# A selective-scan language-model tower: the u * D term is added at the start of each pair's sum instead of after its sixth unit

## The chip, the cores and the metric

The kernel runs on one core of a Trainium2 chip. The metric is device time in microseconds (us) of one execution, as the median of several runs. The engines are TensorE (PE in the profile; its weight loads are PEld), VectorE (DVE), ScalarE (ACT), GpSimd (POOL) and the queue of SyncE (SP), which issues most DMAs. Each runs its own list of instructions in order and waits on semaphores that the others raise.

## The reference, cut to what matters

Token embeddings with a spectral feature go through a layer norm and a bidirectional selective-scan block, then a low-rank linear layer, attention and a quantised MLP. The change lies in the selective-scan block. For each direction:

```
x_dbl = einsum('bld,ed->ble', u, xproj_w)            # u: 2 x 1024 x 512
dt = softplus(einsum(x_dbl[..., :16], dt_w) + dt_b)
dA = exp(dt[..., None] * A)                          # 16 states
dBu = dt[..., None] * Bm[:, :, None, :] * u[..., None]
h = dA_t * h + dBu_t                                 # scan over 1024 tokens
y = einsum('bdn,bn->bd', h, C_t)                     # sum over the 16 states
y = (y + u * D) * silu(z)
out = einsum('bld,ed->ble', y, out_w)
```

The sum over 16 states and the term u * D are what the change touches.

## The kernel before

The scan block is cut into NCH = 8 **chunks** c of 512 tokens: two sequences, two directions, two halves. The 512 channels of a chunk are MI = 4 blocks of 128, taken as two **pairs**. For each pair the 16 states are worked one after another; one state of one pair is a **unit**, so a chunk has UNITS = 32 units, i = 0 to 31, and pair 0 is i = 0 to 15. One unit passes through the engines like this:

- POOL, `drive` (L577): state = dtu * B, into one of RING = 7 slots of the tile `state`. It waits until TensorE has reduced the unit seven earlier.
- ACT, `decays` (L1252): two activations (L1269) write exp(dt * A) into one of two sets of PSUM banks; it waits for the unit two earlier. In chunks that open a sequence it first copies the end of that unit's scan to `carry` (L1265).
- DVE, `scan` (L1640): two scans of 512 tokens (L1654), and for most units `weigh` (L1656), the product with C (L1661). For five or six units of a pair (ON_POOL), POOL does that product instead (`weigh_here`, L602); unit 0 of each pair is one of these.
- TensorE, `reduce_state` (L788): eight transposes (L796), which accumulate the product into PSUM banks 0 and 1, token-major. A unit that POOL weighs is reduced REDUCE_LAG = 2 units later. So unit 1 of a pair, not unit 0, is the first that is reduced: it **opens** the sum. Its first transposes have `start=True`, which overwrites the banks, and it waits first for `y_gated` of the pair before and then for its own product (`weighed`).
- TensorE, `add_skip` (L779): eight matmuls u * diag(D) (L785) into the same banks, at the unit i % 16 == SKIP_AT = 5, behind that unit's reduction.
- DVE, `take_y` (L1664): when all 16 units are reduced, banks 0 and 1 times the gate (L1669), into `zT`; this raises `y_gated`. It stands at unit 1 of the next pair, between that unit's scans and its product with C (L1661).

Between the units' reductions TensorE does the work of `side` (L871), in program order: at i = 0 to 2 the gated output of the chunk before is transposed (L763), which ACT copies (L1250); at i = 3 and 4 its output projection (L772), which DVE adds to the residual (L1675); at i = 6 to 14 the convolved input projection of the next chunk (`project_u`, L727), whose results ACT turns into u (L1223, at its units 12 and 17); at i = 16 L743, and at i = 17 and 18 the first two z projections (L735), which ACT takes at its unit 21 (L1229); at i = 20 and 24 L756, whose results ACT takes with L1246; at i = 28 and 29 two more z projections. In the last chunk, c = 7, the first stages of the layers behind the scan stand in these places (L822, L829, L837), and ACT copies what L837 gives at L1335. In the first chunk z projections and transposes stand at i = 2, 4 and 6.

On each engine the order is the order of the code; nothing else rearranges it. In the text the chunks are called first (c = 0) to last (c = 7).

Of the kernel before, what the change touches and what calls it, by code (L numbers as in the profile page):

```python
# [30 lines left out]
NST = 16  # L31
# [43 lines left out]
ON_POOL = ((0, 3, 6, 8, 11), (0, 3, 6, 8, 10, 12))  # L75
DRIVE_LEAD = 3
REDUCE_LAG = 2
SKIP_AT = 5
TAKE_AT = 1


# [4 lines left out]
def slot_of(c):  # L86
    return c % 2
# [6 lines left out]
def unit(c, i):  # L94
    return UNITS * c + i


def on_pool(n):
    return n % NST in ON_POOL[n // NST % PAIRS]
# [21 lines left out]
def tower(nc, x, out):  # L121
    g = x.__getitem__
    ctx = ExitStack()
    with ctx:
# [252 lines left out]
        def chunk_start(c):  # L377
            b, _, h = CHUNKS[c]
            return b * SEQ + h * CHUNK

        def padded_start(c):
            b, _, h = CHUNKS[c]
            return b * PADDED + PAD + h * CHUNK

        def need(eng, signal, count):

            if count > 0:
                eng.wait_ge(signal, count)

        def wait_weighed(eng, n):  # L390
            if n >= 0:
                eng.wait_ge(pool_weighed if on_pool(n) else weighed, WEIGHED_RANK[n])
# [264 lines left out]
        def _(pe):  # L657
            for j in range(FR_BANKS):
                pe.wait_ge(frame_ready, j + 2)
                pairs = range(FR_BANK * j, min(FR_BANK * (j + 1), FPAIRS))  # L660
                for f in pairs:
                    at_ = 4 * FREQ * (f - FR_BANK * j)
                    mm = pe.matmul(bank[j][0:VOCAB, at_:at_ + 4 * FREQ], frame_hot[:, f, :], dft_win[:, :],
                                   start=True, stop=True)
# [22 lines left out]
            for f in range(FHALF):  # L687
                mm = pe.matmul(bank[6][0:NFR, 0:ENC], mag[:, :, f], proj_w[:, f, :],
                               start=(f == 0), stop=(f == FHALF - 1))
# [86 lines left out]
            def y_block(t, m2):  # L776
                return bank[t // 2][:, (t % 2) * DM + m2 * P:(t % 2) * DM + (m2 + 1) * P]

            def add_skip(c, pair):  # L779

                d = CHUNKS[c][1]
                for t in range(TB):
                    for m2 in range(2):
                        m = 2 * pair + m2
                        pe.matmul(y_block(t, m2), u_s[slot_of(c)][:, m, t * P:(t + 1) * P], skip[:, d, m, :],  # L785
                                  start=False, stop=False, skip_group_check=True)

            def reduce_state(c, i):  # L788
                n = unit(c, i)
                opens = REDUCED_RANK[n] % NST == 1  # L790
                if opens:
                    need(pe, y_gated, PAIRS * c + i // NST)
                wait_weighed(pe, n)
                for t in range(TB):
                    for m2 in range(2):
                        mm = pe.matmul(y_block(t, m2), state[:, n % RING, m2, t * P:(t + 1) * P], ident[:, :],  # L796
                                       is_transpose=True, start=(opens and t % 2 == 0 and m2 == 0),
                                       stop=(REDUCED_RANK[n] % NST == 0),
                                       skip_group_check=True)
                mm.then_inc(reduced, 1)  # L800
# [185 lines left out]
            for c in range(NCH):  # L986
                for i in range(UNITS):
                    if not on_pool(unit(c, i)):
                        reduce_state(c, i)
                    if i >= REDUCE_LAG and on_pool(unit(c, i - REDUCE_LAG)):  # L990
                        reduce_state(c, i - REDUCE_LAG)
                    if i % NST == SKIP_AT:
                        add_skip(c, i // NST)
                    side(c, i)

            def transpose_norm(r):
# [67 lines left out]
            for kind, g_ in REST:  # L1064
# [32 lines left out]
                if kind == "mlp":  # L1097
# [3 lines left out]
                    for m in range(MH):  # L1101
# [3 lines left out]
                        for k in range(KD):  # L1105
                            mm = pe.matmul(bank[2 + n % 4], w1[:, k, m * P:(m + 1) * P], x_[:, k, :],  # L1106
                                           start=(k == 0), stop=(k == KD - 1))
# [851 lines left out]
```

## Time and profile before

| | |
|---|---|
| median of 3 runs | 1163.73 us (1163.71 to 1163.74) |
| the profiled execution, its own time | 1166.54 us |
| its span, first to last instruction | 1164.7 us |
| busy: PE, DVE, POOL, ACT | 978.5, 957.7, 897.4, 667.6 us |
| TensorE's mean granted clock | 0.89 of full |
| the 256 units of the scan | from 58 to 958 us, some 112 us a chunk |
| TensorE's L796 (transposes), L785 (u * D) | 314.6 and 32.7 us busy |

The shares of busy time are averages over stages, and no engine is busy throughout. What sets the pace in one stretch is read from the chain of waits there, and from the idle time of the engines that wait for the chain. The granted clock has two levels here, 1.0 (2.4 GHz) and 0.50 (1.2 GHz).

### The profile page before, as it was taken

Reading aid. Unit: us, or ns where it says so; the run is one execution under the profiler, and the core shown is the slowest. Engines: PE = TensorE matmul, PEld = TensorE weight load, DVE = VectorE, ACT = ScalarE, POOL = GpSimd, SP = SyncE. Lnnn points to the kernel's source line nnn. Section 1 sums busy time; section 2 is a strip of 40 time slices with the busy share of each in tenths; the row PEclk is TensorE's granted clock in tenths of the full one; section 3 lists DMA queues with packets and bytes.
Section 4 is the critical chain, followed back from the end, with each engine's and each line's share of the span. In section 5 each row is a group of like instructions: output and inputs, shape, how many; then the busy total and the mean of one; then the engine's idle time right before and its main releaser. Section 6 shows DMA issues by size and latency. Waiting matters only on the chain.

```text
span 1164.7 us, 13195 instructions
## 1 busy us (share of the span) xinstructions
PE 978.5 (84%) x4436; PEld 659.5 (57%) x4436; DVE 957.7 (82%) x1079; ACT 667.6 (57%) x1111; POOL 897.4 (77%) x419
## 2 busy tenths in 40 slices
PE   7879868986997599779977997799675788989998
PEld 5455546555755465556456555655464566666654
DVE  4878989899989998998989899989899988534231
ACT  3876864576468546765775476558665752323332
POOL 4689899889979998999899989988999866310000
PEclk8879978987998799779978987898788899999999
DMA  8335454444445444344445544443574421000011
GB/s 263 109 109 169 128 165 153 148 147 145 154 136 172 151 162 152 137 154 150 157 146 164 162 147 137 153 163 129 161 253 146 139 67 42 1 0 1 1 37 37
DMA packets 86032, 149.82 MB, mean 129 GB/s; under 512 B 12018, under 2 KB 17992, under 8 KB 85674
## 3 DMA queue, kind: packets, MB, share of 16 engines
q1 hardware_dynamic: 85132, 148.38, 39.3%
q8 instruction: 35, 0.57, 0.2%
q10 hardware_dynamic: 832, 0.60, 0.2%
q14 instruction: 33, 0.26, 0.1%
HBM read 146.33 MB, written 2.62 MB: 128 GB/s over the span
## 4 chain that ended last, share of the span: by engine, by line
PE 52%; DVE 21%; issue 8%; ACT 8%; POOL 6%; DMA 4%; SPq 0%; POOLq 0%; DVEq 0%; ACTq 0%
PE psum L727 17%; PE psum L796 11%; DVE psum L1654 10%; PE psum L1106 5%; PE psum L772 4%; DVE state L1661 4%; DVE state L1654 4%; DMA b_bc<-bc_scratch 3%; PE psum L1037 3%; POOL state L583 3%; PE psum L1013 3%; PE psum L735 2%; POOL state L602 2%; ACT psum L1269 2%; PE psum L829 2%
## 5 line engine op out<-in xcount | busy, mean ns | idle before, releaser
L583 POOL TENSOR_TENSOR state<-dtu,b_bc 128x1024 f32<-128x1024 f32 x255 | 594.7, 2361 | 8.9 <-PE psum L796 8.8
L796 PE MATMUL psum<-ident,state 128*128 128x128 f32 x2048 | 314.6, 312 | 152.0 <-DVE state L1661 120.4
L796 PEld LDWEIGHTS psum<-ident,state 128*128 128x128 f32 x2048 | 276.5, 162 | 244.9 <-DVE state L1661 109.1
L1269 ACT ACTIVATE psum<-dt,a_neg 128x512 f32<-128x512 f32 x512 | 331.9, 682 | 144.0 <-DVE state L1661 113.1
L602 POOL TENSOR_TENSOR state<-state,c_bc 128x1024 f32<-128x1024 f32 x88 | 207.5, 2358 | 50.5 <-issue 27.1
L1654 DVE TENSOR_TENSOR_SCAN psum<-psum,state 128x512 f32<-128x512 f32 x168 | 195.9, 1211 | 25.5 <-ACT psum L1269 20.4
L1654 DVE TENSOR_TENSOR_SCAN psum<-psum,carry,state 128x512 f32<-128x512 f32 x168 | 206.0, 1272 | 9.3 <-ACT psum L1269 8.9
L1661 DVE TENSOR_TENSOR state<-psum,c_bc 128x1024 f32<-128x1024 f32 x168 | 205.6, 1224 | 5.3
L727 PE MATMUL psum<-normT,fold_w 128*128 128x512 f32 x448 | 201.5, 592 | 0.2 <-ACT normT L1206 0.2
L727 PEld LDWEIGHTS psum<-normT,fold_w 128*128 128x128 f32 x448 | 80.5, 190 | 81.5 <-issue 81.5
L1654 DVE TENSOR_TENSOR_SCAN state<-psum,carry,state 128x512 f32<-128x512 f32 x88 | 107.8, 1267 | 5.1 <-ACT psum L1269 5.1
L1654 DVE TENSOR_TENSOR_SCAN state<-psum,state 128x512 f32<-128x512 f32 x88 | 102.5, 1207 | 10.9 <-POOL state L583 7.7
L735 PE MATMUL psum<-z_w,normT 128*128 128x512 f32 x128 | 69.3, 672 | 0.0
L1265 ACT COPY carry<-psum 128x2 f32<-128x2 f32 x84 | 13.2, 158 | 89.5 <-DVE state L1661 89.3
L1232 ACT ACT_TABLE_LOAD x49 | 62.9, 1283 | 0.9
L772 PE MATMUL psum<-out_w,dtu 128*128 128x256 f32 x256 | 58.7, 382 | 5.5 <-ACT dtu L1250 5.5
L1106 PE MATMUL psum<-xT,w 128*128 128x512 f32 x128 | 55.7, 593 | 0.8 <-ACT xT L1329 0.8
L772 PEld LDWEIGHTS psum<-out_w,dtu 128*128 128x128 f32 x256 | 47.4, 190 | 13.7 <-ACT dtu L1250 7.9
L1855 DVE TENSOR_TENSOR mlp_q<-psum,b_q 128x512 f16<-128x512 f32 x8 | 5.5, 692 | 52.8 <-PE psum L829 52.8
L756 PE MATMUL psum<-low,row_w 49*128 49x512 f32 x64 | 43.2, 808 | 0.0
L1106 PEld LDWEIGHTS psum<-xT,w 128*128 128x128 f32 x128 | 24.0, 190 | 29.8 <-issue 28.2
L618 POOL TENSOR_TENSOR qT<-rope 128x512 f32<-128x512 f32 x4 | 5.1, 1272 | 45.7 <-DVE rope L1832 41.2
(153 smaller groups left out, 1064.7 us busy)
## 6 DMA issues: line engine op xcount, KB each, us to landing
b_bc<-bc_scratch SPq DMA_DIRECT2D x256, 256.0 KB, 3.7
c_bc<-bc_scratch SPq DMA_DIRECT2D x256, 256.0 KB, 3.7
w<-in_w SPq DMA_DIRECT2D x2, 1024.0 KB, 7.1
out<-resid SPq DMA_DIRECT2D x8, 256.0 KB, 2.2
conv_bc<-in_f_conv_w SPq DMA_DIRECT2D x1, 1024.0 KB, 9.8
conv_bc<-in_b_conv_w SPq DMA_DIRECT2D x1, 1024.0 KB, 9.3
proj_w<-in_proj_w SPq DMA_DIRECT2D x1, 654.5 KB, 5.7
ids<-in_ids SPq DMA_DIRECT2D x2, 256.0 KB, 6.0
```

The lines of the kernel that those rows point to most:

```text
L583: pool.tensor_tensor(state[:, n % RING, :, :], dtu_s[slot_of(c)][:, 2 * pair:2 * pair + 2, :], b_bc[:, r, :].unsqueeze(1).to_broadcast([P, ...
L602: pool.tensor_tensor(h, h, c_bc[:, r, :].unsqueeze(1).to_broadcast([P, 2, CHUNK]), ALU.mult).then_inc(pool_weighed, 1)
L727: mm = pe.matmul(dst, fold_w[:, d, k, tap, m * P:(m + 1) * P], normT[:, k, off:off + CHUNK], start=(tap == 0 and k == 0), stop=(tap == TAP ...
L735: mm = pe.matmul(dst, normT[:, k, off:off + P], z_w[:, d, k, :], start=(k == 0), stop=(k == KD - 1))
L756: mm = pe.matmul(dst, row_w[0:LOW + 1, d, m * P:(m + 1) * P], low[0:LOW + 1, :], start=True, stop=True)
L772: mm = pe.matmul(dst[:, t * DM:(t + 1) * DM], dtu_s[slot_of(c)][:, m, tb * P:(tb + 1) * P], out_w[:, d, m, :], start=(m == 0), stop=(m == ...
L796: mm = pe.matmul(y_block(t, m2), state[:, n % RING, m2, t * P:(t + 1) * P], ident[:, :], is_transpose=True, start=(opens and t % 2 == 0 an ...
L1106: mm = pe.matmul(bank[2 + n % 4], w1[:, k, m * P:(m + 1) * P], x_[:, k, :], start=(k == 0), stop=(k == KD - 1))
L1232: act.preload_act_table_set("natural_log_exp_and_others")
L1269: act.activation(banks[:, m2, :], dt_s[slot_of(c)][:, m, :], ACT.Exp, scale=a_neg[:, d, q, m:m + 1]).then_inc(decay_ready, 1)
L1654: dve.tensor_tensor_scan(to, a, h, start, ALU.mult, ALU.add).then_inc(scanned, 1)
L1661: dve.tensor_tensor(state[:, n % RING, :, :], slot_banks(n), c_bc[:, r, :].unsqueeze(1).to_broadcast([P, 2, CHUNK]), ALU.mult).then_inc(we ...
```

## The change

`add_skip` is called from `reduce_state` of the unit that opens a pair, behind the wait for `y_gated` and ahead of the wait for that unit's product. Its first matmul of each bank has `start=True`, and all transposes now accumulate. The call at the sixth unit and the constant SKIP_AT are gone. No instruction is added or removed.

```diff
                         pe.matmul(y_block(t, m2), u_s[slot_of(c)][:, m, t * P:(t + 1) * P], skip[:, d, m, :],
-                                  start=False, stop=False, skip_group_check=True)
+                                  start=(t % 2 == 0 and m2 == 0), stop=False, skip_group_check=True)
...
                 if opens:
                     need(pe, y_gated, PAIRS * c + i // NST)
+                    add_skip(c, i // NST)
                 wait_weighed(pe, n)
...
-                                       is_transpose=True, start=(opens and t % 2 == 0 and m2 == 0),
+                                       is_transpose=True, start=False,
...
-                    if i % NST == SKIP_AT:
-                        add_skip(c, i // NST)
                     side(c, i)
```

On TensorE, from the transposes of i = 0 to the first input projection at i = 6 of a chunk other than the first and the last, before (L763 gated transposes, L796 a unit's transposes, L772 output projection, L785 u * D, L727 input projection):

```order
L763 MATMUL psum<-ident,zT 128x128 x8
L796 MATMUL psum<-ident,state 128x128 x8
L763 MATMUL psum<-ident,zT 128x128 x4
L796 MATMUL psum<-ident,state 128x128 x16
L763 MATMUL psum<-ident,zT 128x128 x4
L772 MATMUL psum<-out_w,dtu 128x256 x8
L796 MATMUL psum<-ident,state 128x128 x8
L772 MATMUL psum<-out_w,dtu 128x256 x8
L796 MATMUL psum<-ident,state 128x128 x16
L785 MATMUL psum<-skip,u 128x128 x8
L727 MATMUL psum<-normT,fold_w 128x512 x4
```

The same stretch after the change, whose lines are numbered one lower up to the opening (u * D is L784):

```order
L762 MATMUL psum<-ident,zT 128x128 x8
L784 MATMUL psum<-skip,u 128x128 x8
L796 MATMUL psum<-ident,state 128x128 x8
L762 MATMUL psum<-ident,zT 128x128 x4
L796 MATMUL psum<-ident,state 128x128 x16
L762 MATMUL psum<-ident,zT 128x128 x4
L771 MATMUL psum<-out_w,dtu 128x256 x8
L796 MATMUL psum<-ident,state 128x128 x8
L771 MATMUL psum<-out_w,dtu 128x256 x8
L796 MATMUL psum<-ident,state 128x128 x16
L726 MATMUL psum<-normT,fold_w 128x512 x4
```

The eight matmuls have moved ahead of unit 1, and the input projection follows the sixth unit's transposes directly.

On TensorE, the opening of pair 1 in the same chunks, from i = 14 to i = 23, before (L743 and L756 the projections of i = 16 and i = 20, L735 the z projections):

```order
L727 MATMUL psum<-normT,fold_w 128x512 x4
L796 MATMUL psum<-ident,state 128x128 x8
L743 MATMUL psum<-u,xp_w 48x512 x4
L796 MATMUL psum<-ident,state 128x128 x8
L735 MATMUL psum<-z_w,normT 128x512 x2
L796 MATMUL psum<-ident,state 128x128 x16
L735 MATMUL psum<-z_w,normT 128x512 x2
L796 MATMUL psum<-ident,state 128x128 x8
L756 MATMUL psum<-low,row_w 128x512 x2
L796 MATMUL psum<-ident,state 128x128 x16
L785 MATMUL psum<-skip,u 128x128 x8
```

And after:

```order
L726 MATMUL psum<-normT,fold_w 128x512 x4
L796 MATMUL psum<-ident,state 128x128 x8
L742 MATMUL psum<-u,xp_w 48x512 x4
L784 MATMUL psum<-skip,u 128x128 x8
L796 MATMUL psum<-ident,state 128x128 x8
L734 MATMUL psum<-z_w,normT 128x512 x2
L796 MATMUL psum<-ident,state 128x128 x16
L734 MATMUL psum<-z_w,normT 128x512 x2
L796 MATMUL psum<-ident,state 128x128 x8
L755 MATMUL psum<-low,row_w 128x512 x2
L796 MATMUL psum<-ident,state 128x128 x32
```

Here they have moved ahead of unit 17 and of both z projections, and the transposes of units 19 and 21 run into those of the next ones.

## Rows read from the trace of the kernel before

**Rows 1.** The page: span, and busy time of each engine
```profile
span 1164.7 us, 13195 instructions
...
PE 978.5 (84%) x4436; PEld 659.5 (57%) x4436; DVE 957.7 (82%) x1079; ACT 667.6 (57%) x1111; POOL 897.4 (77%) x419
```

**Rows 2.** Chain of waits, third chunk: start us, length us, engine, tile, line, records
```profile
292.19 3.66 PE psum L796 x16
...
296.32 0.59 ACT dtu L1250
...
296.96 3.72 PE psum L772 x16
...
306.76 1.79 PE psum L785 x16
```

**Rows 3.** Timeline of DVE, third chunk: start, length, instruction, [idle before, releaser]
```profile
286.29 1.21 DVE L1669 TENSOR_TENSOR zT<-psum,zT 128x1024 f32<-128x1024 f32 x1
...
305.05 0.69 DVE L1675 TENSOR_TENSOR resid<-resid,psum 128x512 f32<-128x512 f32 x1 [0.78 <-PE psum L772]
...
308.03 1.22 DVE L1661 TENSOR_TENSOR state<-psum,c_bc 128x1024 f32<-128x1024 f32 x1
...
327.97 2.35 DVE L1654 TENSOR_TENSOR_SCAN psum<-psum,state 128x512 f32<-128x512 f32 x2 [3.72 <-ACT psum L1269]
...
344.81 1.23 DVE L1669 TENSOR_TENSOR zT<-psum,zT 128x1024 f32<-128x1024 f32 x1 [1.73 <-PE psum L796]
```

**Rows 4.** Timeline of TensorE, third chunk
```profile
288.77 1.86 PE L796 MATMUL psum<-ident,state 128*128 128x128 f32 x8 [4.85 <-DVE state L1661]
...
311.82 1.04 PE L796 MATMUL psum<-ident,state 128*128 128x128 f32 x8
...
352.66 1.88 PE L735 MATMUL psum<-z_w,normT 128*128 128x512 f32 x4
...
356.47 1.37 PE L796 MATMUL psum<-ident,state 128*128 128x128 f32 x8 [1.93 <-DVE state L1661]
```

**Rows 5.** Windows of TensorE, third chunk: stretch, length, busy (records), clock, DMA share, GB/s
```profile
289.00:289.50 0.50, 0.50 (x4) 0.50 0.00 0
...
295.00:295.50 0.50, 0.50 (x5) 0.50 0.87 315
295.50:296.00 0.50, 0.50 (x5) 0.80 0.94 348
```

**Rows 6.** Timeline of ACT and POOL, third chunk
```profile
324.95 0.69 ACT L1223 ACTIVATE u<-psum,conv_b 128x512 f32<-128x512 f32 x1 [2.91 <-PE psum L727]
...
355.79 1.09 ACT L1229 ACTIVATE zT<-psum 128x512 f32<-128x512 f32 x2
...
327.27 2.36 POOL L602 TENSOR_TENSOR state<-state,c_bc 128x1024 f32<-128x1024 f32 x1 [2.28 <-PE psum L796]
```

**Rows 7.** Timeline, openings of the second and of the fourth chunk
```profile
176.02 1.21 DVE L1669 TENSOR_TENSOR zT<-psum,zT 128x1024 f32<-128x1024 f32 x1
...
186.61 0.59 ACT L1250 COPY dtu<-psum 128x512 f32<-128x512 f32 x1 [2.77 <-PE psum L763]
...
399.05 1.21 DVE L1669 TENSOR_TENSOR zT<-psum,zT 128x1024 f32<-128x1024 f32 x1
...
407.51 0.59 ACT L1250 COPY dtu<-psum 128x512 f32<-128x512 f32 x1 [0.64 <-PE psum L763]
```

**Rows 8.** Chain of waits, first chunk and last chunk
```profile
63.62 3.60 PE psum L796 x16
...
927.49 1.79 PE psum L785 x16
```

**Rows 9.** Timeline of TensorE and DVE, first chunk and last chunk
```profile
58.24 1.94 PE L796 MATMUL psum<-ident,state 128*128 128x128 f32 x8 [0.83 <-DVE lin_w L1714]
...
73.62 2.35 DVE L1654 TENSOR_TENSOR_SCAN psum<-psum,state 128x512 f32<-128x512 f32 x2 [4.31 <-ACT psum L1269]
...
934.06 2.47 DVE L1654 TENSOR_TENSOR_SCAN psum<-psum,carry,state 128x512 f32<-128x512 f32 x2 [1.76 <-ACT psum L1269]
```

More of the change, by code:

```diff
@@ L77 @@
 REDUCE_LAG = 2
-SKIP_AT = 5
 TAKE_AT = 1
```

## The prediction

> **What bounds the kernel now.** The page [rows 1] comes first: TensorE, DVE and POOL are each busy for 77 to 84% of the span, so no engine bounds the whole, and the stretch that the change touches has to be found in the chain of waits. I took the third chunk and compared the others with it.
>
> In the third chunk the chain enters TensorE at 292.19 us with the transposes of units 2 and 0 and stays on it until DVE's `take_y` at 344.81; the one piece of another engine is ACT's copy at 296.32 [rows 2, 3]. In this order stand the gated transposes, the output projection, u * D at 306.76 and the input projections. So between units 2 and 15 the chunk goes at TensorE's pace. The engines that wait say the same. DVE stands idle three times in the stretch, 0.78 us for the output projection, 3.72 us for ACT's decay, and 1.73 us for the last transposes [rows 3]: 6.2 us. The 3.72 is TensorE's too, since ACT had waited 2.91 us for an input projection just before [rows 6]. POOL waits 2.28 us there [rows 6].
>
> The pieces ahead of 292.19 are DVE's. At the opening TensorE is idle: `take_y` ends at 286.29 + 1.21 = 287.50 [rows 3], the opening unit's transposes start at 288.77 after 4.85 us of idleness [rows 4], and they run at half clock: the granted clock is 0.50 at 289.0, and still 0.50 at 295.0 [rows 5]. At the second opening it is not idle, only behind the z projections: 1.93 us, up to 356.47 [rows 4].
>
> In the six chunks from the second to the seventh this pattern repeats, in every other one with smaller gaps on DVE.
>
> **The change, part by part.** *Out of the sixth unit.* 16 records (8 matmuls) of u * D took 1.79 us at full clock, on the chain [rows 2]. Everything behind them up to `take_y` moves 1.79 us earlier, unless another wait ends later. Six chunks: 10.7 us.
>
> *Into the first opening.* The 16 records now start at 287.5, ahead of the wait for unit 1's product. At half clock a record is 3.66 / 16 = 0.229 us (units 2 and 0), at full clock 1.79 / 16 = 0.112 us [rows 2]. u * D at half clock is in no row; by the doubling it is 3.6 us, an estimate, against 1.3 us of idle time that it fills. So unit 1 is reduced some 2.3 us later than before. What waits for that? Behind it on TensorE stand four gated transposes, then units 2 and 0, available only at 292.19. POOL's ring asks for unit 1 seven units on, over 10 us later, and DVE does not ask for it at all. So it is the end of the opening that counts: the second set of gated transposes, which ACT copies at 296.32 [rows 2].
>
> Work from the start: 16 + 8 + 4 records, then 16 + 4: 48 records. At half clock the first 28 last 6.4 us, longer than the 4.6 us until units 2 and 0 are there, so TensorE has no gap from 287.5 on. What it did before the clock rose is the point: before, it waited once more and its last run began at 292.19 [rows 2], and the clock rose at about 295.7, 3.5 us later [rows 5]; over the seven openings that I read this was 3.4 to 4.9 us. After the change the unbroken run begins 4.7 us earlier. With the rise at R after its start the opening ends at R + (48 - R / 0.229) x 0.112 = 5.4 + 0.51 R: 7.1 us for R = 3.4, 7.9 for 4.9, and I take 7.5. Before, from the end of `take_y` to ACT's copy: 9.38 us in the second chunk, 8.82 in the third, 7.25 in the fourth, where the clock rose early [rows 2, 3, 7]; 8.9 to 9.3 in the next three. That gives 1.9, 1.3, -0.2 and three times 1.6: 7.8 us. Both ends: if the clock rises no earlier than it did (8.2 us after the start in the third chunk), 5.4 + 4.2 = 9.6, a loss of 0.8; if it does not fall at all, TensorE only waits for units 2 and 0, and the end is 4.65 + 20 x 0.112 = 6.9, a gain of 1.9.
>
> One rule speaks against counting this term. The Trainium skill, "TensorE: Matmul & The Clock Gate", section "What's actually happening", says of the clock's ramp that it is under 1% of a typical span and "don't fit to a specific cold count", because the count changes with the moment at which a run begins. The fourth chunk's 7.25 us beside 9.38 agrees with the last half; by this rule the 7.8 us are dropped, and the sum is the better end of the first rival.
>
> *Where the gain is capped.* With both terms TensorE would be up to 3.7 us early at unit 7. That unit's product ends at 308.03 + 1.22 = 309.25, and TensorE takes it at 311.82 [rows 3, 4]: 2.57 us. DVE is earlier itself by the 0.78 us that it no longer waits, so the cap is 3.35; in the other chunks I find 2.85 to 3.35. ACT's wait of 2.91 and POOL's of 2.28 come near their ends too, but DVE's 6.2 us hold, and `take_y` waits for TensorE until the last. After the caps: 3.15, 3.1, 1.6, 3.35, 2.85 and 3.35, together 17.4 us.
>
> *Into the second opening.* u * D stands behind L743 there, with the clock full. It takes the 1.93 us of idle time [rows 4] and leaves 0.14. The z projections come 1.79 us later: the second of them ends at 352.66 + 1.88, less the 0.04 to 0.1 that the modelled end overlaps, so near 354.5, then 356.3; ACT wants it after the first half of its 1.09 us at 355.79, at 356.34 [rows 4, 6]. This costs nothing, with hardly a tenth to spare; units 19 and 21 lose what stood behind them, where TensorE waits anyway. Cost: 0, up to 0.2 us a chunk.
>
> *First and last chunk.* In the first, u * D runs at half clock from 58.24 [rows 9], while unit 2's product is not there until 63.62; units 2 and 0 took 3.60 us at half clock on the chain [rows 8]. With TensorE at work from 58.24 on the clock should be up by then: 1.8 us, which DVE's 4.31 us of waiting [rows 9] can take. At the sixth unit ACT and unit 7's product allow only some 0.3. Sum 2.1, ends 0 and 4. In the last chunk DMAs and POOL set the pace of pair 0, but u * D of pair 1 is on the chain at 927.49, ahead of L837 [rows 8], and DVE's wait of 1.76 behind it [rows 9] goes: 1.7, ends 0 and 1.8.
>
> Sum: 17.4 + 2.1 + 1.7 = 21.2 us. The profiled execution took 1166.54 us, 1.84 more than its span and 2.81 more than the median of the runs; so 1145.3 for it, and **1142.5** for the median.
>
> **The rivals.** *The openings give nothing back.* The clock rises when it would have risen, or at any moment: the term is between 0 and -0.8 us a chunk. Then 6 x 1.79 + 2 = 12.7 us less, or 8 us less: 1151 to 1156. For it: the fourth chunk shows that the moment of the rise moves by itself. Against it: in all seven openings the rise came 3.4 to 4.9 us after an unbroken run began.
>
> *The clock never falls in the openings*, since TensorE's idle time shrinks from 4.85 to 3.6 us: all six chunks reach the caps near 3.3, and the first gives 4: 26 us, 1138.
>
> *The relief is swallowed.* If POOL or DVE were at their limit from one chunk to the next, TensorE's lead would end in a wait, and only the ends would gain: 0 to 3 us, 1161 to 1164. The 6.2 us of idle time on DVE speak against it.
>
> *Slower: the second opening.* ACT's order has no room: while it waits for the second z projection no decay is made, and DVE stops two units later. It decides once u * D and what follows take over 1.9 us. At half clock u * D would be 3.6: 1.7 late, seven times, 11.9 us, against the 8 to 10 us that are left of the gain if the openings give nothing: 2 to 4 us slower, 1166 to 1168. Against it: TensorE has run unbroken for 50 us there.
>
> **How the numbers follow.** Forecast 0.60 (1138.5 to 1147), openings give nothing 0.20, clock never falls 0.08, swallowed 0.06, slower 0.06. A measurement of this kernel can tell about 0.2%, 2.3 us, from no change. Faster: 0.60 + 0.20 + 0.08 = 0.88; same 0.06; slower 0.06. The range leaves out the last two and takes in the best case and the poorer end of the openings: 1137 to 1155.
>
> **What would show it.** In the changed kernel's third chunk: TensorE starts u * D within 0.1 us of the end of `take_y` and shows no gap until ACT's copy; the clock is at 1.0 within 5 us of that start; the copy comes 7 to 8 us after `take_y`. DVE's 3.72 us shrink below 1.5, ACT's 2.91 below 0.6. At the second opening TensorE's 1.93 us of idleness shrinks to about 0.1, and ACT's L1229 still shows no wait for L735. The chunks shorten by about 3 us each, pair 0 alone. I am wrong if ACT waits at L1229 for z, if the clock stays at 0.50 past 6 us, or if DVE's gaps only move to another line.

## The result, and the profile after

The changed kernel takes 1147.62 us (median of 4 runs, 1147.45 to 1149.36), the kernel before beside it 1163.74: a ratio of 0.9849, with a 95% interval of 0.9826 to 0.9872. That is 16.1 us less, where the forecast was 21.2 us less (1142.5) and its range 1137 to 1155. The profiled execution took 1149.36 us, against 1166.54 before; all stretches below are of these two executions, whose spans differ by 17.1 us.

The head of the page of the changed kernel: the span, and busy time of each engine.

```profile
span 1147.6 us, 13180 instructions
...
PE 975.0 (85%) x4436; PEld 658.0 (57%) x4436; DVE 956.9 (83%) x1079; ACT 668.5 (58%) x1111; POOL 897.0 (78%) x419
```

Against [rows 1] no engine has less work; TensorE's instructions are the same in number, and its busy time fell by 3.5 us. What went is waiting, and time at half clock. The chunks are numbered here by c, so c = 2 is the third chunk. TensorE's timeline in its first opening (start, length, instruction, in brackets the idle time before and its releaser):

```profile
283.82 3.78 PE L784 MATMUL psum<-skip,u 128*128 128x128 f32 x16 [4.64 <-DVE zT L1667]
287.40 1.91 PE L796 MATMUL psum<-ident,state 128*128 128x128 f32 x8
289.10 1.03 PE L762 MATMUL psum<-ident,zT 128*128 128x128 f32 x4
289.96 1.92 PE L796 MATMUL psum<-ident,state 128*128 128x128 f32 x16
291.71 0.60 PE L762 MATMUL psum<-ident,zT 128*128 128x128 f32 x4
292.99 3.72 PE L771 MATMUL psum<-out_w,dtu 128*128 128x256 f32 x16 [0.68 <-ACT dtu L1248]
```

And the windows there (stretch, length, busy time with records, granted clock, DMA share, GB/s); the last two are of c = 3, whose `take_y` ends at 394.50:

```profile
283.50:284.00 0.50, 0.18 (x1) 0.50 0.20 78
...
289.50:290.00 0.50, 0.50 (x5) 0.54 0.82 270
290.00:290.50 0.50, 0.50 (x6) 1.00 0.87 283
...
398.50:399.00 0.50, 0.50 (x5) 0.50 0.49 156
399.00:399.50 0.50, 0.50 (x5) 0.81 0.67 221
```

`take_y` ends at 282.56 + 1.21 = 283.77, and u * D starts 0.05 us later. It runs at half clock, 287.40 - 283.82 = 3.58 us, and TensorE has no gap until ACT takes the second copy at 292.35, 8.58 us after `take_y`; before it was 8.82 [rows 2, 3]. From the share of 0.54, the clock rose just before 289.96, 6.1 us after u * D began; in c = 3 from 0.81 near 399.19, 4.6 us after it.

DVE's timeline: the third chunk's `take_y`, all its idle times up to the next `take_y`, and a row of c = 3; then the same row of c = 3 in the kernel before.

```profile
282.56 1.21 DVE L1667 TENSOR_TENSOR zT<-psum,zT 128x1024 f32<-128x1024 f32 x1
...
301.08 0.69 DVE L1673 TENSOR_TENSOR resid<-resid,psum 128x512 f32<-128x512 f32 x1 [0.57 <-PE psum L771]
...
322.20 2.35 DVE L1652 TENSOR_TENSOR_SCAN psum<-psum,state 128x512 f32<-128x512 f32 x2 [1.93 <-ACT psum L1267]
...
339.05 1.23 DVE L1667 TENSOR_TENSOR zT<-psum,zT 128x1024 f32<-128x1024 f32 x1 [1.73 <-PE psum L796]
...
432.12 2.47 DVE L1652 TENSOR_TENSOR_SCAN psum<-psum,carry,state 128x512 f32<-128x512 f32 x2 [0.47 <-ACT psum L1267]
```

```profile
438.96 2.47 DVE L1654 TENSOR_TENSOR_SCAN psum<-psum,carry,state 128x512 f32<-128x512 f32 x2 [1.55 <-ACT psum L1269]
```

Against [rows 3], 0.78 became 0.57 and 3.72 became 1.93, while the last 1.73 stayed: 2.00 us less waiting, and the stretch from `take_y` to `take_y` went from 58.52 to 56.49 us. In c = 3 1.55 became 0.47, and the stretch went from 56.95 to 55.87. So a chunk gains just what DVE waits less.

ACT in the third chunk, and TensorE at the second opening:

```profile
292.35 0.58 ACT L1248 COPY dtu<-psum 128x512 f32<-128x512 f32 x1 [1.60 <-PE psum L762]
...
317.37 0.69 ACT L1221 ACTIVATE u<-psum,conv_b 128x512 f32<-128x512 f32 x1
319.19 0.69 ACT L1221 ACTIVATE u<-psum,conv_b 128x512 f32<-128x512 f32 x1 [1.13 <-PE psum L726]
...
350.03 1.27 ACT L1227 ACTIVATE zT<-psum 128x512 f32<-128x512 f32 x2
```

```profile
342.50 2.05 PE L784 MATMUL psum<-skip,u 128*128 128x128 f32 x16
...
348.73 1.88 PE L734 MATMUL psum<-z_w,normT 128*128 128x512 f32 x4
350.71 1.09 PE L796 MATMUL psum<-ident,state 128*128 128x128 f32 x8
```

ACT's wait of 2.91 us [rows 6] for the input projection is 1.13 now. At the second opening TensorE's 1.93 us of idleness [rows 4] are gone, and ACT's two z copies have no wait ahead of them; they last 1.27 us instead of 1.09, the 0.18 being the second one's wait inside the pair. DVE has no gap there.

By stretches, the 17.1 us of the span are made up so:

| stretch | forecast | measured |
|---|---|---|
| pair 0 of c = 1 to 6 (`take_y` to `take_y`) | 17.4 | 13.9 (3.08, 2.03, 1.08, 2.44, 2.74, 2.56) |
| pair 1 of c = 0 to 6 | 0 | 0.6 (0.67, -1.01, 0.00, -0.54, 0.21, 0.89, 0.42) |
| first chunk up to its `take_y` | 2.1 | 1.0 |
| last chunk | 1.7 | 1.6 |

Chunk by chunk, what pair 0 gained is the 1.79 us of u * D at the sixth unit [rows 2] plus what the opening (from the end of `take_y` to ACT's second copy) ended earlier, to 0.02 us in c = 1, 2, 4 and 6. In c = 3 and 5 it is less; there the stretch is 55.87 and 55.86 us long, and no version below gets an odd-numbered chunk under 55.85. In us:

| | c = 1 | 2 | 3 | 4 | 5 | 6 |
|---|---|---|---|---|---|---|
| opening ends earlier by | 1.30 | 0.24 | -0.60 | 0.65 | 1.09 | 0.78 |
| that and 1.79 | 3.09 | 2.03 | 1.19 | 2.44 | 2.88 | 2.57 |
| pair 0 is shorter by | 3.08 | 2.03 | 1.08 | 2.44 | 2.74 | 2.56 |

### The profile page after: what moved, and what is told of

Same layout as the page of the kernel before. It is cut to its first block, busy times and chain, and to the rows that moved or that the text cites. A ratio compares the mean times of both kernels' runs of the same rounds, so it can differ in the third digit from the quotient of the medians.

```text
span 1147.6 us, 13180 instructions
## 1 busy us (share of the span) xinstructions
PE 975.0 (85%) x4436; PEld 658.0 (57%) x4436; DVE 956.9 (83%) x1079; ACT 668.5 (58%) x1111; POOL 897.0 (78%) x419
## 4 chain that ended last, share of the span: by engine, by line
PE 54%; DVE 19%; ACT 9%; issue 8%; POOL 7%; DMA 3%; SPq 0%; POOLq 0%; DVEq 0%; ACTq 0%
PE psum L726 17%; PE psum L796 11%; DVE psum L1652 8%; PE psum L1104 5%; PE psum L771 4%; POOL state L582 4%; DVE state L1652 3%; PE psum L734 3%; PE psum L1035 3%; DVE state L1659 3%; DMA b_bc<-bc_scratch 3%; PE psum L1011 3%; POOL state L601 2%; PE psum L784 2%; ACT psum L1267 2%
## 5 line engine op out<-in xcount | busy, mean ns | idle before, releaser
L796 PE MATMUL psum<-ident,state 128*128 128x128 f32 x2048 | 296.6, 300 | 100.9 <-DVE state L1659 75.2
L796 PEld LDWEIGHTS psum<-ident,state 128*128 128x128 f32 x2048 | 263.7, 156 | 181.9 <-DVE state L1659 103.8
L784 PE MATMUL psum<-skip,u 128*128 128x128 f32 x256 | 48.1, 364 | 37.5 <-DVE zT L1667 36.7
L784 PEld LDWEIGHTS psum<-skip,u 128*128 128x128 f32 x256 | 44.3, 269 | 46.0 <-DVE zT L1667 38.7
```

## The experiments

Each kernel has the times of the kernel before beside it, from the same chip. The table gives the ratio to it, and from the profile of each: the mean time from the end of `take_y` to ACT's second copy over the openings of c = 1 to 6 (with the lowest and the highest), pair 0's stretches of c = 1 to 6 together, and pair 1's of c = 0 to 6, in us. A profile is one execution; some kernels below vary by 2 to 7 us from run to run.

| kernel | ratio (95%) | opening's end | pair 0 | pair 1 |
|---|---|---|---|---|
| before | 1 | 8.79 (7.25 to 9.38) | 350.9 | 376.2 |
| the change | 0.9849 (0.9826 to 0.9872) | 8.22 (7.82 to 8.58) | 337.0 | 375.6 |
| e1_left_out | 0.9900 (0.9874 to 0.9926) | 8.59 (7.25 to 9.29) | 340.4 | 373.6 |
| e2_pair0 | 0.9874 (0.9854 to 0.9894) | 8.19 (7.78 to 8.48) | 336.9 | 376.5 |
| e4_behind | 0.9855 (0.9834 to 0.9877) | 8.65 (8.23 to 8.99) | 339.3 | 373.6 |
| e5_twice | 0.9945 (0.9920 to 0.9971) | 8.16 (8.13 to 8.24) | 347.1 | 375.7 |
| e3_pair1 | 0.9937 (0.9921 to 0.9953) | 8.13 (7.14 to 9.17) | 346.9 | 373.3 |
| e11_pair1_left_out | 0.9989 (0.9974 to 1.0004) | 8.80 (7.26 to 9.38) | 350.9 | 376.2 |
| e6_warm | 0.9821 (0.9807 to 0.9834) | 7.20 (7.13 to 7.28) | 333.0 | 375.4 |
| e9_warm_alone | 1.0010 (0.9998 to 1.0023) | 8.59 (7.26 to 9.26) | 351.8 | 376.5 |
| e10_pair1_warm | 0.9949 (0.9932 to 0.9967) | 8.12 (7.13 to 9.14) | 346.9 | 374.2 |
| e7_late | 0.9796 (0.9783 to 0.9810) | 7.63 (7.13 to 8.63) | 334.0 | 372.0 |
| e12_pair1_at27 | 0.9969 (0.9955 to 0.9983) | 8.55 (7.15 to 9.38) | 349.5 | 371.2 |
| e8_late_warm | 0.9773 (0.9752 to 0.9794) | 7.20 (7.13 to 7.26) | 333.0 | 369.7 |

**e1: u * D left out.** What are the openings worth, once the sixth unit is relieved?

```diff
-                    if i % NST == SKIP_AT:
-                        add_skip(c, i // NST)
```

> The kernel before without u * D: add_skip is never called, so the output lacks that term. TensorE has 256 matmul records less than either kernel. Theory (the gain has two parts: 1.79 us a chunk off the sixth unit, and TensorE's full clock coming earlier in the opening because u * D fills idle time there): the openings stay as they were, some 8.7 us from the end of take_y to ACT's second copy of a gated block, so only the sixth unit's part comes: 6 x 1.79 plus some 2 us in the first and last chunk, 1150 to 1152 us. That is 3 to 4 us slower than the changed kernel (1147.6), though it does less. Rival (the openings give nothing, all that counts is that u * D left the sixth unit): leaving it out is at least as fast as moving it, 1147.6 us or less, since no opening has to carry it.

The theory's time was just about met (0.9900 of 1163.74 is 1152.1). The kernel that leaves the work out is slower than the one that moves it, 0.9900 against 0.9849. TensorE and ACT in the opening of c = 1:

```profile
181.10 1.94 PE L796 MATMUL psum<-ident,state 128*128 128x128 f32 x8 [6.68 <-DVE state L1659]
...
184.64 3.68 PE L796 MATMUL psum<-ident,state 128*128 128x128 f32 x16 [0.75 <-DVE state L1659]
```

```profile
189.11 0.59 ACT L1248 COPY dtu<-psum 128x512 f32<-128x512 f32 x1 [2.67 <-PE psum L763]
```

Without u * D TensorE stands idle for 6.68 us and again for 0.75, runs the opening's transposes at half clock, and ACT gets its copy 9.29 us after `take_y`, against 8.08 with the change. Pair 0 is 10.5 us shorter than before, close to the 6 x 1.79 of the sixth unit; the change has 3.4 more, so the opening gives something back. The rest of the 6.1 us between the two spans is not the openings of these six chunks: e1 is 3.8 us longer up to the first `take_y` (1.3 of them ahead of the first scan) and 1.0 longer in the last chunk, and 2.0 shorter in pair 1.

Nor did the openings quite stay as they were. That of c = 2 ends 0.43 us later than before and that of c = 5 1.65 earlier. With 1.79 added, the shifts give pair 0's gain to 0.01 us in c = 1, 2, 4 and 6 (1.87, 1.36, 1.67, 1.79), while c = 3 and 5 stop at 55.85 and 55.86 us with 1.10 and 2.74. So 1.79 us is the right price, but that the sum comes so near to 10.7 is partly luck.

**e2: pair 0 alone moved.**

```diff
-                    if i % NST == SKIP_AT:
+                    if i == SKIP_AT + 16:
                         add_skip(c, i // NST)
```

(In `reduce_state`, besides, `add_skip` is called for pair 0 alone, with the `start` flags to match.)

> Only pair 0's u * D is moved to the opening; pair 1's stays at its sixth unit. Theory: nearly all of the gain is pair 0's, and pair 1 gives only what its u * D stood on in the last chunk: 1149.3 us (1148.5 to 1150.5). Rival (the second opening costs time, up to 1.7 us a chunk, that the first has to earn): this kernel is faster than the full change, 1140 to 1146 us.

The theory held: 0.9874 of 1163.74 is 1149.1. Pair 0's move alone gives pair 0's whole gain, 336.9 against 337.0, and nearly all of the time; the intervals of the two ratios overlap. Pair 1's move costs nothing on top of it: the rival fell. The difference between the two spans, 2.9 us, is 0.9 in the last chunk's pair 1, 1.3 up to the first `take_y` and 1.1 in pair 1 of c = 0 and 1, less 0.4 in the rest.

**e4: u * D behind the opening unit's transposes**, in both pairs. TensorE's unbroken run then begins with unit 1's product, 1.2 us after `take_y`.

```diff
                     if i >= REDUCE_LAG and on_pool(unit(c, i - REDUCE_LAG)):
                         reduce_state(c, i - REDUCE_LAG)
-                    if i % NST == SKIP_AT:
+                    if i % NST == 1:
                         add_skip(c, i // NST)
```

> u * D stands behind the transposes of the opening unit (units 1 and 17) instead of ahead of them; the transposes open the sum as in the kernel before. It has left the sixth unit, but it no longer fills the idle time ahead of the first product. Theory: TensorE's unbroken run starts at the first product, 1.2 us later, so the opening ends 1 to 1.3 us later in each of six chunks: 1153 to 1156 us. Rival (only the place that it left counts): 1147.6 us, as the change.

The theory fell: the ratio is that of the change. TensorE in c = 2, and windows of c = 2 and 5:

```profile
285.10 1.94 PE L796 MATMUL psum<-ident,state 128*128 128x128 f32 x8 [5.59 <-DVE state L1661]
286.83 3.33 PE L785 MATMUL psum<-skip,u 128*128 128x128 f32 x16
```

```profile
289.50:290.00 0.50, 0.50 (x6) 0.78 0.98 315
...
617.00:617.50 0.50, 0.50 (x4) 0.60 0.89 188
```

`take_y` ends at 283.83 there, and TensorE's run starts at 285.10, but the clock rises near 289.7, 5.9 us after `take_y` and 4.6 after the start, against 6.2 and 6.1 with the change. In the other openings it is the same: the rise comes 4.3 to 5.9 us after `take_y` in this kernel (the lowest in c = 5, where `take_y` ends at 613.11) and 4.6 to 6.2 in the change, chunk by chunk 0.05 to 0.35 us earlier than in the change though the run began 1.2 later. So the rise does not follow the start of the run by a fixed time, as the forecast took it to. What the two kernels have in common is that TensorE has no gap ahead of units 2 and 0. In the kernel before, where the first transposes also start 1.27 us after `take_y` [rows 3, 4], it stood idle for 0.6 to 0.8 us there, and the clock rose 8.2 to 9.4 us after `take_y` in five of the six openings and 4.7 in c = 3. That the opening ends only 0.43 us later on average makes pair 0 2.3 us longer; pair 1 is 2.0 shorter, of which 1.5 stand in z projections at i = 28 that last up to 0.37 us less than in the change. So the two kernels' times agree by two differences that cancel.

**e5: useless work in the opening.** The kernel before, and pair 0's u * D done a second time at its opening, where unit 1's first transposes overwrite it.

```diff
                 if opens:
                     need(pe, y_gated, PAIRS * c + i // NST)
+                    if i < NST:
+                        add_skip(c, 0, True)
```

(`True` sets the `start` flags of these eight matmuls.)

> The kernel before with u * D where it stood, and with eight more of the same matmuls at the opening of pair 0, whose results the opening unit's transposes overwrite (start=True): useless work on TensorE, 128 records more. Theory: the openings end as early as in the changed kernel, the sixth unit is as late as before: 3 to 4 us faster than before, 1159.5 to 1161.5 us. Rival (the openings give nothing): no change, 1163.7 us, or slower by what the work costs at half clock, up to 3.6 us a chunk, 1164 to 1185 us.

With 16 records more in each chunk the kernel is faster, by 0.9945. The copy comes 8.13 to 8.24 us after `take_y` in all six chunks, where it was 7.25 to 9.38; the opening's gain and the sixth unit's are two terms, and this is the first by itself, 3.8 us of pair 0: each chunk is shorter, in c = 3 longer, by what its opening shifted, to 0.01 us. The ratio stands for 6.4 us, more than the 3 to 4 expected; the profiled execution, the slowest of six between 1155.63 and 1161.99, has 4.5 less span than before.

**e3 and e11: pair 1.** e3 moves pair 1's u * D alone; e11 leaves it out, with pair 0's at the sixth unit in both.

```diff
-                    if i % NST == SKIP_AT:
+                    if i == SKIP_AT:
                         add_skip(c, i // NST)
```

(That is e11; e3 has besides the call in `reduce_state` for pair 1.)

> Pair 1's u * D alone is moved to its opening; pair 0's stands at the sixth unit as before. Theory (the second opening costs nothing and gains nothing but in the last chunk): pair 0 stretches as before (58.5 to 59.1 us), 0 to 3 us faster than before by the last chunk's 1.7: ratio 0.997 to 1.000. Rival (u * D at the second opening pushes the z projections back past ACT): 0.2 to 1.7 us slower a chunk, ratio 1.001 to 1.010.

> The kernel before with pair 1's u * D left out altogether (pair 0's stays at the sixth unit; nothing is put in its place). It tells why pair 1's move alone gave 7 us where the stretches of pair 1 with an undisturbed clock kept their length within 0.1 us. Theory A (what counts is that u * D is gone from i = 21, after which TensorE comes to the z projections of i = 28 in another state of its clock): the same gain as the move, ratio 0.991 to 0.996. Theory B (what counts is that u * D is worked off at the opening): ratio 0.998 to 1.002.

Neither of e3's expectations held: the move is faster, by 0.9937, 7 us. Leaving u * D out instead moves nothing (0.9989), and each stretch of e11's profile from `take_y` to `take_y` is that of the kernel before within 0.1 us, but for the last pair, which is 1.8 us shorter. So u * D at the sixth unit of pair 1 costs no time ahead of the last chunk, and what e3 gains comes from having it at the opening. But it does not come there: pair 1 of c = 1 to 4 takes 51.25, 54.34, 51.55 and 54.41 us in e3 and 51.20, 54.24, 51.51 and 54.40 in the kernel before. The gain stands in two places, c = 0 and c = 5, where the clock took another course eleven units later. (The profiled execution is the fastest of e3's five, but all five lie below the nine of the kernel before.) The z projection at i = 28 of c = 0 in the kernel before, the same in e3, and windows of e3 at the opening of c = 1 behind it, where `take_y` ends at 173.58:

```profile
161.75 3.62 PE L735 MATMUL psum<-z_w,normT 128*128 128x512 f32 x4
```

```profile
159.70 2.38 PE L735 MATMUL psum<-z_w,normT 128*128 128x512 f32 x4
```

```profile
173.60:174.00 0.40, 0.00 (x0) 1.00 0.44 164
...
178.00:178.50 0.50, 0.11 (x1) 1.00 0.65 209
```

In e3 the z projection lasts 2.38 us instead of 3.62, and the pair 53.62 instead of 55.24; the opening behind it still has the full clock at 173.6, just after `take_y`, has it again by 178.0, and ends 7.25 us after `take_y` instead of 9.38. The same two differences, 1.7 and 2.1 us, stand at c = 5 and 6. Together that is 7.6 of the 9.8 us between the two spans, another 1.6 lie ahead of the first scan, where the programs are alike.

**e6: the change, with TensorE kept at work ahead of the opening.** The eight gated transposes of i = 0, the last work ahead of the wait for `take_y`, are done four times.

```diff
-                for t in range(TB):
+                for t in tuple(range(TB)) * (4 if m < 2 and c < NCH - 1 else 1):
                     mm = pe.transpose(dst[:, t * P:(t + 1) * P], zT[slot_of(c)][:, t, m * P:(m + 1) * P], ident[:, :])
```

> The change, and in every chunk but the last TensorE's eight gated transposes at i = 0, which stand just before the wait for take_y, are done four times over (the same result, overwritten): some 24 extra records of about 0.11 us in the idle time ahead of u * D. Theory (the clock falls because TensorE stands idle for 3.6 to 4.9 us ahead of the opening, and u * D at half clock is what keeps the opening's end above 8 us): the clock stays at 1.0, u * D takes 1.8 instead of 3.57 us, ACT's copy ends 6.9 to 7.3 us after take_y instead of 8.0 on average; the chunks that were 56.4 us long in pair 0 go to the floor of 55.9 that the others already stand on, so 1.5 to 3 us less than the change: ratio to before 0.982 to 0.984. Rival (the moment at which the clock rises has nothing to do with what TensorE does just before, or the repeats only push other work back): ends stay at 8 to 8.5 us, ratio 0.985 to 0.988.

The theory held, at the lower end of its ratio; that ratio's interval still touches the change's, so that the two differ rests on the stretches below. TensorE in c = 2, and windows of c = 2 and, last, c = 5:

```profile
277.05 3.66 PE L762 MATMUL psum<-ident,zT 128*128 128x128 f32 x32
282.74 2.05 PE L784 MATMUL psum<-skip,u 128*128 128x128 f32 x16 [2.04 <-DVE zT L1667]
284.63 1.04 PE L796 MATMUL psum<-ident,state 128*128 128x128 f32 x8
...
287.38 1.97 PE L796 MATMUL psum<-ident,state 128*128 128x128 f32 x16 [1.28 <-DVE state L1659]
```

```profile
281.50:282.50 1.00, 0.00 (x0) 1.00 0.31 98
282.50:284.50 2.00, 1.76 (x15) 1.00 0.04 15
284.50:286.50 2.00, 1.61 (x15) 1.00 0.37 114
...
610.00:613.00 3.00, 3.00 (x16) 0.50 0.10 36
```

The idle time ahead of u * D is 2.04 us instead of 4.64, the clock stays at 1.0, and u * D takes 284.63 - 282.74 = 1.89 us instead of 3.58. So it is in five of the six openings; in c = 5, where `take_y` ends at 608.81, the clock fell 0.9 us after it and was back at 4.3. Every opening ends 7.13 to 7.28 us after `take_y`, pair 0 takes 55.14 us in c = 2, 4 and 6 and 55.86 in the others: 4.0 us less than the change.

**e9 and e10: the same repeats without the change.** In e9 u * D stands at the sixth unit in both pairs, in e10 at the opening of pair 1 only.

> The kernel before, with nothing of the change, and only the gated transposes at i = 0 done four times over in every chunk but the last. Theory (the clock that TensorE has in the opening is worth time by itself): u * D stays at the sixth unit, ACT's copy comes 7.1 to 7.3 us after take_y in every chunk, and pair 0 takes the 56.9 us that the fourth chunk of the kernel before took with its copy at 7.25. Against the profile of before that is 2.1, 1.6, 0, 1.9, 1.7 and 2.0 us in the second to the seventh chunk: 9.3 us less, ratio to before 0.990 to 0.994. Rival (the clock in the opening is not what those chunks wait for, the fourth was short for another reason): ratio 0.998 to 1.003.

> The same, and pair 1's u * D moved to its opening, pair 0's left at the sixth unit. The clock in the openings of pair 0 is then the same in this kernel and in the one beside it, so what is left between the two is the second opening itself. Theory (it gains nothing but the 0.9 us of the last chunk; the 7 us that it seemed to be worth alone were two openings of pair 0 and two z projections that met the full clock): 0 to 3 us less than the kernel beside it, ratio to before 0.988 to 0.993. Rival (the second opening has a gain of its own, of 5 to 8 us): ratio 0.983 to 0.988.

Both theories fell. The repeats alone give nothing, 1.0010, and TensorE in c = 2 of e9, with a window, shows what is different from e6:

```profile
285.41 1.31 PE L796 MATMUL psum<-ident,state 128*128 128x128 f32 x8 [2.45 <-DVE state L1661]
...
288.83 3.67 PE L796 MATMUL psum<-ident,state 128*128 128x128 f32 x16 [1.25 <-DVE state L1661]
```

```profile
286.00:286.50 0.50, 0.50 (x5) 0.58 0.17 33
```

Without u * D behind `take_y` TensorE waits 2.45 us for unit 1's product and 1.25 for the next, the clock falls 1.9 us after `take_y` (which ends at 284.14), and units 2 and 0 take 3.67 us; five of the six copies come late, at 7.99 to 9.26 us. In e6 the same repeats are followed by u * D, its waits of 2.04 and 1.28 us stand on either side of that work, and the clock did not fall in that opening. So it takes both. In e10 the clock of pair 0's openings was not the same as in e9, which my expectation took for granted: in c = 4 it did not fall at all and in c = 6 only for a short while, each behind a pair of 51.18 us instead of 52.9, and the copies came after 7.13 and 7.14 us instead of 9.26 and 7.99. The 6 us between them are thus of the same kind as e3's and don't say what the second opening is worth by itself.

**e7 and e12: pair 1's u * D at i = 27**, into TensorE's idle time ahead of the z projections of i = 28 and 29; e7 with pair 0 as in the change, e12 with pair 0 as before. The last chunk is left alone.

```diff
-                    add_skip(c, i // NST)
+                    if i < NST or c == NCH - 1:
+                        add_skip(c, i // NST)
...
+                    if i == 27 and c < NCH - 1:
+                        add_skip(c, 1)
```

(The `start` flags are set to match.)

> The change for pair 0; for pair 1 u * D stands at i = 27 in all chunks but the last, where TensorE otherwise stands idle for some 5 us before the z projections of i = 28 and 29. Theory (what pair 1 gained or lost from chunk to chunk is the clock at those z projections, which ACT and then DVE wait for): u * D at i = 27 keeps the clock up there, L734 takes 1.8 to 1.9 us instead of up to 3.6, ACT's waits of 1.2 to 2.0 us there go, pair 1 gets 0.5 to 1.5 us shorter in the even-numbered chunks: 2 to 6 us less than the change, ratio 0.980 to 0.984. Rival (ACT's waits there are set by something else, or u * D only pushes the z projections back by its own 1.8 us or more): ratio 0.986 to 0.994.

> The kernel before with pair 1's u * D at i = 27 instead of i = 21 in all chunks but the last; pair 0's stays at the sixth unit. Theory (the z projections of i = 28 at half clock, and the opening behind them, are what pair 1 loses): L735 takes 1.9 us there, pair 1 is 51.2 us in the odd-numbered and 53.3 in the even-numbered chunks, and some of pair 0's openings find the full clock: 5 to 12 us less, ratio 0.990 to 0.996. Rival (u * D at i = 27 is worth nothing without the change at pair 0's opening): ratio 0.998 to 1.003.

e7's theory held and its rival fell: 0.9796 against 0.9849. Pair 1 of c = 0 to 6 is 3.6 us shorter than with the change, and pair 0 is 3.0 shorter too: in four of the six openings the clock is back 3.1 to 4.5 us after `take_y` (4.6 at the earliest in the change), and these end after 7.13 to 7.28 us. The z projection at i = 28 lasted 2.88 to 3.62 us in the change, and 1.88 in six of e7's seven chunks; the seventh (c = 4) took 3.62, and there the pair took 55.06 us instead of 53.3. In e7, c = 4 and 5:

```profile
592.29 3.62 PE L734 MATMUL psum<-z_w,normT 128*128 128x512 f32 x4
...
702.50 1.88 PE L734 MATMUL psum<-z_w,normT 128*128 128x512 f32 x4
```

In e12 the z projections are as short up to c = 5 but for the first, and pair 1's stretches are as forecast, yet with pair 0 as before its openings ended anywhere from 7.15 to 9.38: some 4 us less than the kernel before, which misses the 5 to 12 expected. In its profile pair 1 of c = 0 to 6 is 5.1 us shorter and pair 0 1.4, while the last chunk, whose program is the same, is 2.8 longer.

**e8: e7 and e6 together.**

> Both: the repeated gated transposes at i = 0 and pair 1's u * D at i = 27. If both theories hold the two add: 3.5 to 9 us less than the change, ratio 0.977 to 0.982. If only one holds it is within 0.002 of that one's ratio; if neither, 0.986 to 0.996.

The two add up in the ratio, though not in each stretch: pair 0 takes 333.0 us as in e6, and pair 1 is 2.3 shorter than in e7. It takes 1138.78 us beside 1165.96, a ratio of 0.9773, whose interval (to 0.9794) lies below the change's. ACT's waits for z, as groups by line (busy time, mean ns, idle before and releaser), in the change and in e8, where line 1227 is 1230:

```profile
L1227 ACT ACT_TABLE_LOAD x16 | 20.5, 1283 | 8.2 <-PE psum L734 8.0
...
L1227 ACT ACTIVATE zT<-psum 128x512 f32<-128x512 f32 x32 | 19.0, 598 | 10.6 <-PE psum L734 10.0
```

```profile
L1230 ACT ACT_TABLE_LOAD x16 | 20.5, 1283 | 0.6 <-PE psum L734 0.2
...
L1230 ACT ACTIVATE zT<-psum 128x512 f32<-128x512 f32 x32 | 18.3, 597 | 6.6 <-PE psum L734 6.4
```

Of 18.0 us of waiting 6.6 are left. All six openings end at 7.13 to 7.26 us, and pair 1 of c = 0 to 5 takes 53.2 to 53.3 or 51.2 to 51.5 us: this is the fastest version here, and it beats both kernels.

## Why the prediction was right, and where its size was off

**The bound** was read rightly. A chunk gained what DVE waited less, 2.03 us against 2.00 in c = 2, in pair 0, while pair 1's seven stretches, which nothing was forecast for, got shorter by -1.0 to 0.9 us each and by 0.6 together.

**Out of the sixth unit**, 10.7 us: right at 1.79 us a chunk, as the sums by chunk of the change and of e1 show. Only c = 3, with less waiting on DVE than that, could not take it all: 1.10 us in e1.

**Into the first opening**: the mechanism was right but for one link, the moment of the clock's rise, and by it the size was wrong. This is the term that failed. u * D at half clock was estimated at 3.6 us and took 3.58, it started 0.05 us after `take_y`, and there was no gap. The formula, 5.4 + 0.51 R, holds as well: with the measured R of 6.1 in c = 2 it gives 8.5 where the copy came at 8.58, with 4.6 in c = 3 it gives 7.75 where it came at 7.85. What was wrong is R. I took the 3.4 to 4.9 us from the start of an unbroken run to the clock's rise, as seen before, for a property of the start; it was 4.6 to 6.1 after the change. e4 showed that a run that starts 1.2 us later gets its clock no later; against the kernel before, it is the gap ahead of units 2 and 0 that is gone in both. What sets the moment of the rise stays open. So the openings ended after 8.22 us on average instead of 7.5, and gave 3.5 us instead of 7.8. By the prediction's own test (the clock at half past 6 us) the step fell in c = 2. The Trainium skill, "TensorE: Matmul & The Clock Gate", section "What's actually happening", says of such a ramp "don't fit to a specific cold count". By that rule the time would have been the better end of the first rival, 1151; it came out 3.4 us below that and 5.1 above mine, so the term was there, at half the size. That the clock in the openings and at the z projections is no small thing e8 shows, which gains 8 to 9 us on the change by 0.9773 against 0.9849.

**The caps** were about right in c = 5 (2.74 for 2.85). In c = 1 the 3.08 us, near the cap of 3.15, are the plain sum of the two terms. And c = 3 could gain only 1.08 of the 1.6 put down for it: its DVE had only 1.55 us of waiting to lose ahead of the last one, and kept 0.47; its opening ended 0.6 us later than before, where 0.2 was forecast. In c = 2, 4 and 6 the opening was too late for the caps, and in c = 2 DVE's wait stayed at 1.93, above the 1.5 I had named; ACT's wait moved to the second copy of u, 1.13 us. The six chunks gave 13.9 us for 17.4.

**The second opening** at 0: right for the changed kernel. TensorE's 1.93 us are gone, ACT waits 0.18, DVE not at all, and e2 against the change shows no cost. The rival "slower" had nothing to stand on. What I did not see is that pair 1's move changes the clock's course up to the z projections and the next opening: with pair 0 unmoved that was worth 7 us (e3).

**The first chunk** at 2.1 was too much. TensorE and DVE there in the changed kernel:

```profile
57.60 3.75 PE L784 MATMUL psum<-skip,u 128*128 128x128 f32 x16 [0.83 <-issue]
...
78.98 0.44 PE L707 MATMUL psum<-ident,norm 128*128 128x128 f32 x2 [0.77 <-POOL norm L547]
...
83.32 7.95 PE L726 MATMUL psum<-normT,fold_w 128*128 128x512 f32 x16
```

```profile
71.34 2.35 DVE L1652 TENSOR_TENSOR_SCAN psum<-psum,state 128x512 f32<-128x512 f32 x2 [2.68 <-ACT psum L1267]
...
102.95 2.35 DVE L1652 TENSOR_TENSOR_SCAN psum<-psum,state 128x512 f32<-128x512 f32 x2 [2.99 <-ACT psum L1267]
```

DVE's 4.31 us [rows 9] became 2.68, near the 1.8 forecast. But u * D had filled the time in which TensorE waits for POOL's norm. Now it waits there piece by piece, its clock falls, the input projection at 83.32 takes 7.95 us where it took 7.11, and DVE waits 2.99 us at 102.95 where it waited 1.67. From unit 2's scan, at 59.32, to `take_y` 0.4 us are left; the other 0.6 lie ahead of that scan, where nothing was changed. So even of the 1.0 us only 0.4 can be the change's.

**The last chunk** at 1.7 measured 1.6, though not all where I put it: 0.74 in pair 1, 0.88 in pair 0. DVE's 1.76 us [rows 9] are gone, but `take_y` waits 2.08 us instead of 1.19, behind a projection (L837) that took 5.67 us instead of 4.80, at a lower clock. That the sum was met is luck in part.

**The rivals.** That the openings give nothing is refuted by e1, whose pair 0 gains 3.4 us less without the work, and by e5, which is faster with useless work. That the clock never falls did not come true by the change alone, and neither did its premise: the idle time ahead of u * D in c = 2 was 4.64 us, not 3.6. e6 made it so in five openings of six, and its pair 0 gained 17.9 us on the kernel before, close to the 17.4 that I had expected of the change. That the relief is swallowed did not happen.

**What stays open.** Why the clock met the z projections and openings of c = 0 and 5 differently in e3 is not explained by any run. The difference of 2 to 7 us between runs of one and the same kernel on that chip (1156.75 to 1162.54 for e3) would fit such places going one way or the other, but that was not shown.

## What to carry to other kernels

Work that waits for nothing belongs directly behind a wait that comes from another engine, where it fills idle time and lets TensorE's clock come up earlier for what follows; take the gain at the old place as sure up to what the waiting engine has to lose, and the gain by the clock between both its ends, not from the distance between a start and a rise in other stretches. Before such work is moved, look at what idle time it was filling where it stood, as the first chunk showed. Then look for the next place at which the chain comes to TensorE out of idleness, and put movable work ahead of that one too.

## What the runs showed of the hardware that I had not expected

- Work added to TensorE made the kernel faster: 16 useless records in each chunk's opening gave 0.9945 (e5), and 24 repeated ones gave 4 us of pair 0 with u * D behind them (e6) but nothing without it (e9, 1.0010).
- Taking work away can leave a kernel slower than moving it: 0.9900 without u * D, 0.9849 with it at the opening.
- The moment at which the granted clock rises followed `take_y` by 4.6 to 6.2 us when TensorE's run began at once (the change) and by 4.3 to 5.9 when it began 1.2 us later (e4).
- The same stretch of code, with the same work, took 51.2 or 52.9 us (pair 1 of c = 5, in e3 and in the kernel before); four matmuls in it lasted 2.50 us in one and 3.62 in the other, and the next opening ended after 7.14 or 9.26 us. The two differ in where pair 1's u * D stands.
